# Another order for the first loads, norms, transposes and projections of a mixer-plus-FFN kernel

**Profile.** One profiled execution on the slowest core, in us unless ns is written; L12 is line 12 of the kernel. 1 busy time (PEld: TensorE's weight loads), 2 busy tenths in 40 slices (PEclk: granted clock), 3 DMA queues, 4 the chain that ended last, 5 costly groups with the idle time before them and its releaser, 6 DMA issues.

```text
span 1093.1 us, 17563 instructions
## 1 busy us (share of the span) xinstructions
PE 1047.6 (96%) x5656; PEld 854.8 (78%) x5656; DVE 879.9 (80%) x1318; ACT 655.3 (60%) x1248; POOL 792.9 (73%) x680
## 2 busy tenths in 40 slices
PE   5899999999999999999999999999999869999996
PEld 3677888888888888888888888888887657777785
DVE  6778888888788888888797878888879998888615
ACT  3766665757576657666666666665755537886112
POOL 4267877787687868786967788678764957999433
PEclk9999999999999999999999999999999989999998
DMA  6132424333433334233324242423232411222422
GB/s 241 58 115 60 109 61 131 79 87 68 117 88 78 80 117 108 77 96 95 97 68 127 64 111 62 132 78 87 68 79 68 100 58 58 61 75 77 133 79 78
DMA packets 115946, 99.01 MB, mean 91 GB/s; under 512 B 5392, under 2 KB 95632, under 8 KB 114832
## 3 DMA queue, kind: packets, MB, share of 16 engines
q1 hardware_dynamic: 115856, 97.88, 31.8%
HBM read 95.24 MB, written 2.62 MB: 90 GB/s over the span
## 4 chain that ended last, share of the span: by engine, by line
PE 84%; DVE 7%; POOL 5%; issue 2%; ACT 1%; DMA 1%; SPq 0%; DVEq 0%; POOLq 0%; ACTq 0%
PE pair L425 19%; PE pair L427 19%; PE pair L426 19%; PE pair L541 5%; PE pair L616 4%; PE pair L549 4%; PE pair L617 4%; PE pair L558 4%; PE pair L525 2%; DVE acc L1091 2%; PE pair L521 1%; DVE ln_st L1058 1%; POOL ln_rs L896 1%; PE pair L496 1%; DVE xc L1112 1%
## 5 line engine op out<-in xcount | busy, mean ns | idle before, releaser
L425 PE MATMUL pair<-xT_hi,w_hi 128*128 128x512 f32 x640 | 256.2, 400 | 1.5 <-DVE gate L1102 1.5
L427 PE MATMUL pair<-xT_hi,w_lo 128*128 128x512 f32 x640 | 250.3, 391 | 0.0
L1091 DVE SCALAR_TENSOR_TENSOR acc<-pair,par,acc 128x511 f32<-128x511 f32 (+2 forms) x288 | 215.0, 747 | 43.8 <-ACT acc L693 37.0
L426 PE MATMUL pair<-xT_lo,w_hi 128*128 128x512 f32 x640 | 249.3, 390 | 0.0
L726 ACT ACTIVATE cumb<-cumb,tab 128x128 f32<-128x128 f32 x512 | 156.0, 391 | 0.4 <-DMA cumb<-cum_dram 0.4
L965 POOL TENSOR_TENSOR zbuf<-ybuf,gate 128x512 f32<-128x512 f32 x64 | 84.0, 1313 | 90.1 <-DVE ybuf L1250 90.1
L427 PEld LDWEIGHTS pair<-xT_hi,w_lo 128*128 128x128 f32 x640 | 120.3, 188 | 26.5
L425 PEld LDWEIGHTS pair<-xT_hi,w_hi 128*128 128x128 f32 x640 | 120.5, 188 | 25.0 <-issue 2.2
L426 PEld LDWEIGHTS pair<-xT_lo,w_hi 128*128 128x128 f32 x640 | 120.8, 189 | 23.5
L979 POOL TENSOR_TENSOR z_lo<-zbuf,z_hi 128x512 fp32r<-128x512 f32 x64 | 83.0, 1297 | 64.1 <-ACT z_hi L802 64.1
L704 ACT ACTIVATE th<-acc 128x512 f32<-128x512 f32 x96 | 59.9, 624 | 109.1 <-DVE acc L1091 107.3
(11 more groups left out here) (141 smaller groups left out, 2307.7 us busy)
## 6 DMA issues: line engine op xcount, KB each, us to landing
cumb<-cum_dram SPq DMA_DIRECT2D x64, 512.0 KB, 5.6
w_raw<-in_win SPq DMA_DIRECT2D x72, 256.0 KB, 2.9
ecum<-ecum_dram SPq DMA_DIRECT2D x96, 128.0 KB, 3.5
wo_raw<-in_wo SPq DMA_DIRECT2D x8, 1024.0 KB, 9.2
f_q<-in_gu_q SPq DMA_DIRECT2D x14, 512.0 KB, 3.5
f_q<-in_dn_q SPq DMA_DIRECT2D x14, 256.0 KB, 2.7
f_s<-in_dn_s SPq DMA_DIRECT2D x14, 256.0 KB, 3.6
oacc<-in_x SPq DMA_DIRECT2D x8, 256.0 KB, 5.8
```

What stands on the lines that cost most here:

```text
L425: nc.tensor.matmul(o, l_hi, r_hi, start=first, stop=False)
L426: nc.tensor.matmul(o, l_hi, r_lo, start=False, stop=False)
L427: return nc.tensor.matmul(o, l_lo, r_hi, start=False, stop=final)
L1091: last = nc.vector.scalar_tensor_tensor(out=acc[:, k % 2, d:L], in0=bank[BANKS[n]][:, 0:L - d], scalar=par[:, u // NB, p0 + TAPS - 1 - d:p ...
```

**Starting point.**

- time, median of three: 1093.06 us
- the profiled execution's own time: 1094.95 us
- its span: 1093.1 us
- PE (TensorE) busy: 1047.6 us, 96%
- DVE (VectorE) busy: 879.9 us, 80%
- POOL (GpSimd) busy: 792.9 us, 73%
- ACT (ScalarE) busy: 655.3 us, 60%
- PE busy from 0 to 10, from 10 to 20 us: 1.12, 5.49 us
- PE busy from 20 to 30, from 30 to 40 us: 10.00, 9.99 us
- DVE busy in the same four stretches: 3.43, 9.72, 5.46, 6.94 us

**Task.**

```python
x = hidden_states                                  # (2, 512, 512) f32
h = layernorm(x)
proj = einsum('bld,pd->blp', h, in_proj_w)         # gate, x|B|C, dt
xBC = silu(causal_conv4(proj[x|B|C]) + conv_bias)  # four taps along the tokens
dt = softplus(proj[dt] + dt_bias); dA = exp(dt * -exp(A_log))
state = state * dA + dt * x * B                    # scan over tokens
y = state . C + D * x
yn = y * rsqrt(mean(y * y, group) + eps) * norm_weight * silu(gate)
x = x + layernorm(einsum('bli,di->bld', yn, out_proj_w))
x = x + layernorm(ffn_int4(layernorm(x)))
```

**Patch.** The loads, the four engines' first instructions and the semaphore counts are put in another order; every operation is still there, except that the constants come in two loads instead of one. Four tiles are loaded, normed, transposed and split first, projections 0 and 1 follow, and the second batch's four tiles come between them; the dt products move behind projection 1, and projections 2, 3 and 4 stand where 1, 2 and 3 stood.

```diff
--- before.py
+++ after.py
@@ -313,13 +313,27 @@
 
         @block.sync
         def _(sp):
-            for t in range(4):
+            def first_x(t):
                 sp.dma_start(oacc[:, t, :], x[t * P:(t + 1) * P, :]).then_inc(s_x[t], 16)
-                if t == 1:
-                    sp.dma_start(con[:], consts).then_inc(s_con, 16)
-                    sp.dma_start(wdt_raw, wdt).then_inc(s_wdt, 16)
+
+            def first_w(n):
+                sp.dma_start(first_raw[n], win[0, :, n, :]).then_inc(s_raw[n] if n < 2 else s_first[n - 2], 16)
+
+            first_x(0)
+            sp.dma_start(con[:, 0:1, :], consts[:, 0:1, :]).then_inc(s_con, 16)
+            for t in range(1, NC + 1):
+                first_x(t)
+            first_w(0)
+            first_x(NC + 1)
+            first_w(1)
             sp.dma_start(hp[:, 0:2], hpar).then_inc(s_hp, 16)
             sp.dma_start(par[:], parg).then_inc(s_par, 16)
+            first_x(NC + 2)
+            sp.dma_start(wdt_raw, wdt).then_inc(s_wdt, 16)
+            first_x(NC + 3)
+            sp.dma_start(con[:, 1:4, :], consts[:, 1:4, :]).then_inc(s_con, 16)
+            for n in range(2, NTILE):
+                first_w(n)
 
             def load_w(g, n):
 
@@ -346,10 +360,6 @@
                                      ).then_inc(s_ecum[c % 2], 16)
 
 
-            for n in range(NTILE):
-                sp.dma_start(first_raw[n], win[0, :, n, :]).then_inc(s_raw[n] if n < 2 else s_first[n - 2], 16)
-                if n < 4:
-                    sp.dma_start(oacc[:, n + 4, :], x[(n + 4) * P:(n + 5) * P, :]).then_inc(s_x[n + 4], 16)
             load_wo(0)
 
             sp.wait_ge(pre_dve, 10)
@@ -458,16 +468,21 @@
                 last.then_inc(dt_mm, 1)
 
             pe.wait_ge(s_con, 16)
-            for t in range(NC + 2):
+            for t in range(NC):
                 transpose_x(t)
+            pe.wait_ge(xt_lo_done, NC)
+            project(0, 0, 0, 0)
+            transpose_x(NC)
+            project(0, 0, 1, 0)
+            transpose_x(NC + 1)
+            transpose_x(NC + 2)
             pe.wait_ge(wdt_split, 2)
             dt_product(0)
-            transpose_x(NC + 2)
             transpose_x(NC + 3)
-            project(0, 0, 0, 0)
             dt_product(1)
-            for n in range(1, 4):
+            for n in range(2, 5):
                 project(0, 0, n, 0)
+            pe.wait_ge(s_con, 32)
 
             def transpose_chunks(o, src):
 
@@ -485,7 +500,7 @@
             pe.wait_ge(pre_dve, 8)
             transpose_chunks(bank[5], cum_tok)
             transpose_chunks(bank[3], dt_h)
-            for n in range(4, NTILE - 1):
+            for n in range(5, NTILE - 1):
                 project(0, 0, n, 0)
 
             def sum_squares(q):
@@ -655,9 +670,6 @@
 
         @block.scalar
         def _(act):
-            act.wait_ge(s_wdt, 16)
-            nc.scalar.activation(wdt_hi, wdt_raw, ACT.Copy).then_inc(wdt_split, 1)
-
             def split_w(g, n):
 
                 if isinstance(g, int) and g == 0:
@@ -670,14 +682,10 @@
                 wait(act, ip_done, ((g - 1) * NB + 1) * NTILE + n + 1)
                 nc.scalar.activation(w_hi[:, n, :, :].rearrange("p k c -> p (k c)"), src, ACT.Copy).then_inc(w_hi_done, 1)
 
-            act.wait_ge(s_hp, 16)
-            nc.scalar.activation(hp[:, 2:3], hp[:, 1:2], ACT.Exp).then_inc(pre_act, 1)
-            for t in range(NT):
+            def high_x(t):
                 act.wait_ge(xtp, t + 1)
                 nc.scalar.activation(xT_hi[:, :, t * P:(t + 1) * P], bank[4 + t % 4][:].rearrange("p (k i) -> p k i", k=KT),
                                      ACT.Copy).then_inc(xt_hi_done, 1)
-                if t > 2:
-                    split_w(0, t - 3)
 
             def first_pass(n, b, u):
 
@@ -732,14 +740,32 @@
                 nc.scalar.activation(cumb[:, c % 2, :, :], cumb[:, c % 2, :, :], ACT.Exp, scale=-1.0).then_inc(e_done, 1)
 
 
+            for t in range(NC - 1):
+                high_x(t)
+            split_w(0, 0)
+            high_x(NC - 1)
+            split_w(0, 1)
+            act.wait_ge(s_hp, 16)
+            nc.scalar.activation(hp[:, 2:3], hp[:, 1:2], ACT.Exp).then_inc(pre_act, 1)
             first_pass(0, 0, 0)
+            act.wait_ge(s_wdt, 16)
+            nc.scalar.activation(wdt_hi, wdt_raw, ACT.Copy).then_inc(wdt_split, 1)
+            high_x(NC)
+            split_w(0, 2)
+            first_pass(1, 0, 0)
+            high_x(NC + 1)
+            high_x(NC + 2)
+            split_w(0, 3)
+            high_x(NC + 3)
+            second_pass(0, 0)
+            split_w(0, 4)
             act.wait_ge(pre_dve, 2)
             nc.scalar.activation(dt_abs, dt_abs, ACT.Exp, scale=-1.0).then_inc(pre_act, 1)
             act.wait_ge(pre_dve, 3)
             nc.scalar.activation(dt_ln, dt_e1, ACT.Ln).then_inc(pre_act, 1)
-            first_pass(1, 0, 0)
-            second_pass(0, 0)
-            for n in range(NT - 3, NTILE):
+            first_pass(2, 0, 0)
+            second_pass(1, 0)
+            for n in range(5, NTILE):
                 split_w(0, n)
             for k in range(2):
                 split_wo(0, k)
@@ -760,7 +786,6 @@
                     else:
                         slot([n], 0, 0)
 
-            slot_ahead([2])
             act.wait_ge(pre_dve, 9)
             nc.scalar.activation(w_tok, diff_tok, ACT.Exp).then_inc(pre_act, 1)
             for b in range(NB):
@@ -902,12 +927,17 @@
                                         w_hi[:, n, :, :].rearrange("p k c -> p (k c)").bitcast(F32), ALU.subtract
                                         ).then_inc(w_lo_done, 1)
 
-            for t in range(NT):
+            for t in range(NC):
                 power(t)
-                if t == 1:
-                    pool.wait_ge(wdt_split, 1)
-                    nc.gpsimd.tensor_tensor(wdt_lo, wdt_raw, wdt_hi.bitcast(F32), ALU.subtract).then_inc(wdt_split, 1)
-            for n in range(NTILE):
+            split_w(0, 0)
+            power(NC)
+            split_w(0, 1)
+            power(NC + 1)
+            power(NC + 2)
+            pool.wait_ge(wdt_split, 1)
+            nc.gpsimd.tensor_tensor(wdt_lo, wdt_raw, wdt_hi.bitcast(F32), ALU.subtract).then_inc(wdt_split, 1)
+            power(NC + 3)
+            for n in range(2, NTILE):
                 split_w(0, n)
 
             def over(table, u, c):
@@ -1068,17 +1098,31 @@
                 dve.wait_ge(rstd, k + 1)
                 return nc.vector.tensor_scalar(dst, src, ln_mv[:, k, 0:1], ln_rs[:, k:k + 1], ALU.subtract, ALU.mult)
 
-            for t in range(NT + 3):
-                if t < NT:
-                    dve.wait_ge(s_x[t], 16)
-                    moments(t, oacc[:, t, :])
-                if 0 < t <= NT:
-                    normalize(t - 1, oacc[:, t - 1, :], oacc[:, t - 1, :]).then_inc(normed, 1)
-                if t > 2:
-                    dve.wait_ge(xt_hi_done, t - 2)
-                    sl = slice((t - 3) * P, (t - 2) * P)
-                    nc.vector.tensor_tensor(xT_lo[:, :, sl], bank[4 + (t - 3) % 4][:].rearrange("p (k i) -> p k i", k=KT),
-                                            xT_hi[:, :, sl].bitcast(F32), ALU.subtract).then_inc(xt_lo_done, 1)
+            def stats_x(t):
+                dve.wait_ge(s_x[t], 16)
+                moments(t, oacc[:, t, :])
+
+            def norm_x(t):
+                normalize(t, oacc[:, t, :], oacc[:, t, :]).then_inc(normed, 1)
+
+            def low_x(t):
+                dve.wait_ge(xt_hi_done, t + 1)
+                sl = slice(t * P, (t + 1) * P)
+                nc.vector.tensor_tensor(xT_lo[:, :, sl], bank[4 + t % 4][:].rearrange("p (k i) -> p k i", k=KT),
+                                        xT_hi[:, :, sl].bitcast(F32), ALU.subtract).then_inc(xt_lo_done, 1)
+
+            stats_x(0)
+            for t in range(1, NC):
+                stats_x(t)
+                norm_x(t - 1)
+            low_x(0)
+            norm_x(NC - 1)
+            low_x(1)
+            stats_x(NC)
+            low_x(2)
+            low_x(3)
+            norm_x(NC)
+            stats_x(NC + 1)
 
             def first_use(n, b, u):
 
@@ -1136,6 +1180,17 @@
             dve.wait_ge(pre_dve, 1)
 
             first_use(0, 0, 0)
+            norm_x(NC + 1)
+            low_x(NC)
+            stats_x(NC + 2)
+            stats_x(NC + 3)
+            norm_x(NC + 2)
+            low_x(NC + 1)
+            norm_x(NC + 3)
+            low_x(NC + 2)
+            first_use(1, 0, 0)
+            low_x(NC + 3)
+            second_use(0, 0, 0)
             dve.wait_ge(s_hp, 16)
             dve.wait_ge(dt_mm, NB)
             nc.vector.tensor_scalar(dt_raw, bank[3][:], hp[:, 0:1], None, ALU.add).then_inc(pre_step, 1)
@@ -1165,10 +1220,10 @@
             def by_token(flat, b):
                 return flat.rearrange("p (c b g h) -> p b c g h", c=NC, b=NB, h=HG)[:, b]
 
-            second_use(0, 0, 0)
+            first_use(2, 0, 0)
             dve.wait_ge(pre_pe, 1)
```

(2 more changed lines are left out.)

**Forecast.** TensorE bounds the body, VectorE's in-order queue the first 62 us. VectorE, with 2.31 and 0.69 us more work done but 0.6 us later, is 2.4 us ahead: 1093.06 - 2.5 gives 1090.5 us, range 1086.5 to 1094.0.

**After the run.** New time over old: 1.0056, so slower.

The changed kernel takes 1099.31 us, the median of seven runs (1098.41 to 1100.15), against 1093.06 us: 6.25 us more, ratio 1.0056 with an interval of 1.0046 to 1.0065. The profiled execution took 1099.76 us with a span of 1098.0 us (before: 1094.95 and 1093.1).

The account below looks back on a forecast made before the run.

Parts of the forecast that it names:

- What bounds the start of the kernel: First 62 us: bound by VectorE's in-order queue; whatever moves the first chunk's transposes, at 62.13 us, moves the end.
- What the change removes: VectorE, prologue: waits of 2.98 us for the third token tile and 2.60 us for ScalarE, plus three or so short ones.
- The new wait at projection 0: VectorE, done with four tiles at about 14.5 us, stands some 4 us at the slow-paced first projection's taps.
- The second dt product: In the prologue, it waits for the last low half at about 29.7 us and ends near 32.4, against 31.84 before.
- The lead of VectorE behind that product: VectorE has one tap group (2.31 us) and one silu product (0.69) more done by the second dt product's end.
- The sum: VectorE's extra work done, less 0.6 us lateness, puts it 2.4 us ahead, handed on nearly whole at 62.13: 1090.5 us.
- The case for slower: TensorE, waiting for VectorE, runs dt products slowly, 2.4 us each; dt chain slips 5 us: 1096 us; slower by over 0.5%: 0.06.

**Why the prediction was wrong.**

The main cause of the measured 6.25 us: the serial preparation of dt starts about 6 us later, because VectorE's norms of the second batch's tiles 5 to 7 stand in its queue behind the taps of projection 0, and the second dt product needs all of that batch. It started at 34.55 us instead of 28.50. With these norms put ahead of the taps in the changed kernel, the product started at 28.56 us and the time was 1095.07 us: 4.2 of the 6.25 us were back, and it was still 1.4 us above runs of the kernel before taken beside it (1093.70), which is unexplained. In that order the norms took 0.54 to 0.55 us each and the first dt product 2.9 us, so the 4.2 us are what the place in the queue, the long norms and the slow product cost together. With the second dt product put behind two projections in the kernel before, and nothing else changed, the time was 1099.33 us, 5.6 us over those runs; there the first chunk was 2.15 us later than in the first trace of the kernel before, and 1.8 us more arose behind it.

- **What bounds the start of the kernel: right for this change.** The forecast was that whatever moves the start of the first chunk moves the end. It moved from 67.50 to 71.89 us; the offset was still 4.15 us at 512 us, and from the first chunk to the end both kernels took about 1026 us. It does not hold for every change: with matmuls that feed nothing put into TensorE's wait in the changed kernel, the first chunk came 2.45 us sooner and the time was 1100.15 us.
- **What the change removes: half right.** The third tile's statistics start at 6.74 us without a wait, instead of at 8.92 after 2.98 us of waiting. But VectorE's wait for ScalarE, 2.60 us before and also listed as removed, stood there again, 2.20 us at 33.81, besides the new wait at projection 0: in the new order, too, the last tile's transposes stand on TensorE behind the first dt product.
- **The new wait at projection 0: right in kind.** VectorE was said to stand some 4 us at the taps of a projection at the slow pace. It stood 3.23 us; the projection ran from 13.66 to 18.70 us, forecast was 13 to 18.
- **The second dt product: this is the step that failed.** It was to end near 32.4 us, 0.6 us later than before. VectorE read it at 37.68, 5.84 us later than its 31.84 before. The last low half, which the product waits for, was put at 29.7 us and was done at 34.50. Three terms were missing or too small. Against the forecast's rounded times they come to some 5.6 us, more than the 4.8 us between 29.7 and 34.50, so their sizes are approximate:
  - The taps of projection 0 began at 19.80 us and not at about 18.5 (some 4 us after 14.5): 1.3 us.
  - The norms of tiles 6 and 7 took 1.76 and 1.41 us where one takes 0.54, since GpSimd was at a subtraction when they began: 24.77 to 26.57 and 27.23 to 28.50 us; each norm ended 0.29 us after it. That is 2.1 us (1.22 and 0.87). The trace of the kernel before already had this price, in norms of 1.35 and 1.43 us beside a subtraction of GpSimd. The Trainium skill, page "SBUF — State Buffer", section "Who interferes with whom", says that VectorE and GpSimd share a pair of ports, that an instruction holds it until it is done, and that `tensor_scalar` can be one of those that need it; the trace agrees: these norms, which are `tensor_scalar`, ended just behind GpSimd's subtraction, while the taps beside another one (29.30 us, three in 2.30) took no longer than elsewhere (2.31).
  - TensorE had waited 3.63 us for the norm of tile 6, and the first dt product then took 4.9 us, at 0.43 us from matmul to matmul and a granted clock of 0.50, the 1.2 GHz level; the sum had no term for a slow product there. The transposes of tile 7 stand behind it, and VectorE waited 2.20 us for them. With TensorE kept busy through that wait, the granted clock between 25 and 45 us was 1.00 instead of 0.83, the product took 2.85 us and the second one started 2.27 us sooner. The Trainium skill, page "TensorE: Matmul & The Clock Gate", section "Wait — 56ns, not 53.3ns?", has 426.7 and 215.7 ns for matmuls of 512 columns at the two levels of the clock; the trace's 0.43 us agrees with the first, and its 0.23 us at the fast pace lies a little above the second.
- **The lead of VectorE behind that product: half its size.** VectorE was to have three taps and one silu product (2.31 and 0.69, 3.0 us) behind it already. From VectorE's reading of the product to the first chunk the changed kernel takes 34.2 us (71.89 - 37.68) against 35.7 (67.50 - 31.84) in one trace of the kernel before and 36.35 (66.55 - 30.20) in another: 1.45 or 2.1 us won. Where the rest went is not traced.
- **The sum.** 2.5 us less were forecast (2.4 by its own terms). The chain starts 5.84 us late and 1.45 us are won behind it, so the start of the first chunk is 4.39 us later than in one trace of the kernel before; against the other one it is 7.48 less 2.14, 5.34 us. The remaining 1 to 2 us of the 6.25 are not traced: both traces of the kernel before are of runs of 1094.9 us, above its median of 1093.06.
- **The case for slower came nearer, and was half right.** The forecast named TensorE at the slow pace in both dt products and a chain 5 us late, at 1096 us, and gave slower by over 0.5% only a chance of 0.06. The chain was that late and more, but only the first product was slow (the second took 2.86 us, 34.55 to 37.41); the later taps and the long norms made the rest. It held TensorE's idle time for a remote case, though the sum itself left it waiting for VectorE's norms.

A rival is that too little work is left for TensorE behind the dt chain (it idles 4.03 us there). No run supports it: with one projection moved there the hole shrank to 0.40 us and the time rose to 1102.25 us, though that edit also left the dt chain uncovered; and with the norms put ahead of the taps the hole stayed, at 4.04 us, and 4.2 us came back.

**What to carry to other kernels.**

Ahead of moving work forward, find the longest serial chain of the prologue and the last input that it needs; here that was the second batch, and everything put ahead of that batch's norms in an in-order queue delayed the chain, however early the first projection began. Where a reordering makes TensorE wait, price the product behind the wait at the slow pace as well, and follow what is queued behind it: here it took 4.9 us behind an idle 3.63 us, and 2.85 us with the idle time filled. In such a sum, take the time that VectorE's instruction needs from a place where GpSimd is as busy as it will be: one norm took 0.54 us alone and 1.41 to 1.76 us beside GpSimd's subtractions.

**What the runs showed that was not expected.**

- The loop keeps a late start: the offset between the kernel before and the changed one is 4.15 us at 111 us (111.28 against 107.13) and 4.15 us at 512 us. Nothing of it is made up in between.
- A start 2.45 us sooner was worth nothing in the changed kernel with 16 matmuls put into the wait of TensorE that feed nothing (1100.15 us, against 1099.31), in two traces out of two: from the first chunk to the end it took 1028.8 and 1029.1 us instead of 1026.1, at a granted clock of 0.83 instead of 0.89 between 850 and 910 us and 0.93 instead of 1.00 between 1005 and 1030 us. The unchanged kernel's two traces differ there too, 0.91 and 0.83 between 850 and 910 us. What sets these clocks is open; an earlier start alone does not, for with the norms ahead of the taps the first chunk came at 65.50 us and the clocks were 0.89 and 1.00. So the last 250 us, where TensorE waits often, can take back some 3 us, and a gain of that size at the start has to be timed at the end.
